# The first six groups of edges gather raw rows of x; GpSimd's constants move to VectorE and ScalarE

## The chip, the cores and the metric

One core of one Trainium2 chip runs the program. The metric is the device time of one execution in microseconds (us), as the median of several executions. Five engines work from queues of their own: TensorE (PE; PEld is its weight load), VectorE (DVE), ScalarE (ACT), GpSimd (POOL) and SyncE (SP, which here issues transfers). Each engine runs its instructions in the order written and waits on semaphores that the others raise.

## The reference, cut to what matters

```python
# x: (3125, 256); src, dst: (53125,) sorted by dst; edge_weight: (53125,)
h = layernorm(x)                                   # per row, no scale or shift
support = h @ weight
msgs = support[src] * edge_weight[:, None]
x = x + segment_sum(msgs, dst, 3125) + bias
y = layernorm(x)
logits = y @ Wg + bg                               # 8 experts, the best 2 taken
w = softmax(top2(logits))
x = x + sum over the chosen e of w_e * (gelu(y @ W1[e] + b1[e]) @ W2[e] + b2[e])
```

The kernel sums the weighted, normalised rows of a node's edges first and multiplies by `weight` afterwards, which is the same by linearity.

## The kernel before

**Head.** The 3125 rows of x are loaded into `x_sb` in five chunks by SP (L455). VectorE takes mean and variance of each row (L1181, L1134, L1182), ScalarE the root (L773), VectorE the scales (`scales`, L1137 to L1144), ScalarE writes the normalised rows to `xn_sb` (L781), and SP stores them to `xn_d` in device memory (L460). In the same stretch the edge lists arrive as `e_int`, `xe_int` and `we_f` (one row of 512 edges for each of 104 groups), PE turns them (`columns`, L910) and VectorE copies them out (`table`, L1172) as `src_t`, `ew_t`, `rel_t`: for group n and column c, a partition's source row, weight and place. VectorE then works out `before_i`, a count that is zero for these inputs and skips a general path on every engine, and raises `s_tables` (L1206). GpSimd spends the head on constants: ramps and fills for the routing, the cleared accumulator `acc` (six fills, L652) and `s_const` at their end (L653).

**Edge loop.** A group is 512 edges: four columns of 128 edges. For each column GpSimd issues one indirect transfer that fetches 128 rows of `xn_d` into a place of the ring `G` (`gather_groups`, L670 to L677). The ring `G` and the selection ring `S` hold 8 groups, so group n may be fetched when PE has used group n - 8 (`main.used`). For each group VectorE makes `S`, which has the edge's weight where the edge's destination lies in a window of 48 nodes (`marks`, L1250, and `weigh`, L1256); PE multiplies `G` by `S` into one of two places of `ps_agg` (`group`, L952); VectorE adds that to `acc` at the window's base (`add`, L1215). The first eight groups' `S` are made in one stretch (L1262 to L1265). While the first pairs of groups run, ScalarE and VectorE also split the first two experts' weights into a high and a low part (`SPLIT_AT`, L805 and L1284).

**Nodes and experts.** When a chunk of nodes has all its edges, PE multiplies its sums by the GNN weight, VectorE adds x and bias and normalises, the experts are chosen, and GpSimd sends the rows to the experts' tiles in `y_d` by indirect transfers (`send`, L679). SP has filled the tiles with blank rows from the tile `fill` (`fill_paced`, L491), paced by `main.used`. From then on PE alternates between expert tiles (L1056, L1071) and the remaining groups of edges, in an order written out in the table `PAIRS_AT`. Gathers and sends are one queue on GpSimd: `for c, a, z in zip(CHUNKS, [0] + SEND_AT, SEND_AT)` (L721). After the last group GpSimd fetches kept results (L703) and, in the last sweep, adds tiles to the result (L718).

Where GpSimd's gathers begin is set by these lines:

```python
pool.wait_ge(s_tables, 1)                                              # L655
n_pre = pool.value_load(before_i[0:1, 0:1], min_val=0, max_val=NWIN)   # L656
pool.wait_ge(s_xn_rows, 32 * NC)                                       # L657: all of xn_d is stored
```

Of the kernel before, what the change touches and what calls it, by code (L numbers as in the profile page):

```python
# [84 lines left out]
def gnn_moe_layer(nc, x, src, dst, edge_w, w_gnn, b_gnn, w_gate, b_gate, w1, b1, w2, b2, out):  # L85
# [35 lines left out]
    ACC_PARTS = 6  # L121
    NA = N + WIN + -(N + WIN) % (ACC_PARTS // KD)
# [101 lines left out]
    with ExitStack() as ctx:  # L224
# [11 lines left out]
        iota_x = sb("iota_x", [128, X])  # L236
# [4 lines left out]
        thr = sb("thr", [128, X, TPE])  # L241
# [36 lines left out]
        ve, sq, nwt, rstd, nmr = (sb(n, [P, NB]) for n in ("ve", "sq", "nwt", "rstd", "nmr"))  # L278
        guess = sb("guess", [P, NB], i32)
# [33 lines left out]
        with ExitStack() as early:  # L313
            x_sb = sb("x_sb", [P, NB, D], f32, early)
            xn_sb = sb("xn_sb", [P, NB, D], f32, early)
            e_int, xe_int = (sb(n, [NG, GE], i32, early) for n in ("e_int", "xe_int"))
            e_f, xe_f, we_f, rel_f = (sb(n, [NG, GE], f32, early) for n in ("e_f", "xe_f", "we_f", "rel_f"))
            base_f = sb("base_f", [NG, 4], f32, early)
        parts.append(weight_parts(1))
# [22 lines left out]
        s_const, s_edge_zero, s_xn_rows, s_xn = sem("s_const"), sem("s_edge_zero"), sem("s_xn_rows"), sem("s_xn")  # L342
# [7 lines left out]
        s_first = sem("s_first")  # L350
# [99 lines left out]
        def _(sp):  # L450
# [30 lines left out]
            sp.wait_ge(s_const, 1)  # L481
            for k in range(STILL):
                sp.dma_start(r_d[k][KEPT[k] * T:(KEPT[k] + 1) * T, :].rearrange("(h p) d -> p h d", p=128),
                             fill[:, :, 0:D]).then_inc(s_none, 16)
# [4 lines left out]
            sp.dma_start(b2_bc[:, :, :], b2.partition_broadcast(128)).then_inc(s_b2, 16)  # L489

# [111 lines left out]
        def _(pool):  # L602
            own = Order(pool, s_pool).own

            def ramp(to, pattern, base=0, step=0):
                own(pool.iota(to, pattern, base=base, channel_multiplier=step, allow_small_or_imprecise_dtypes=True))

            pool.memset(we_f[:, :], 0.0).then_inc(s_edge_zero, 1)
            own(pool.memset(ident[:, :], 0.0))
            own(pool.affine_select(out=ident[:, :], in_=ident[:, :], compare_op=ALU.not_equal, fill=1.0,  # L610
                                   base=0, pattern=[[-1, 128]], channel_multiplier=1))
            pool.sem_inc(s_ident, 1)
            own(pool.memset(ones[:, :], 1.0))
            own(pool.affine_select(out=tri[:, :], in_=ones[:, :], compare_op=ALU.is_gt, fill=0.0,
                                   base=0, pattern=[[1, 128]], channel_multiplier=-1))
            ramp(iota_w[:, :], [[1, 128]])
            ramp(iota_x[:, :], [[1, X]])
            ramp(iota_mx[:, :], [[1, X]], base=-X)
            ramp(thr[:, :, :], [[0, X], [T, TPE]])
            ramp(thr_w[:, :], [[WIN, NWIN]])  # L620
            ramp(slot_ph[:, :], [[128, TH]], step=1)
            ramp(pad_i[:, :], [[128, TH]], base=N, step=1)
            ramp(room_row[:, :], [[ROOM * T, X]])
            ramp(run[:, :], [[ROOM * T, X]])
            ramp(room_tile[:, :], [[ROOM, X]], base=STILL)
            ramp(limit[:, :, :], [[T, STILL], [ROOM * T, X]], base=T)
            ramp(kept_to[:, :, :], [[T, STILL], [ROOM * T, X]], base=T)
            own(pool.memset(kept_to[:, STILL - 1, VISITS[AHEAD]:VISITS[AHEAD] + 1], 0.0))
            ramp(to_kept[:, :, :], [[-T, STILL], [-(ROOM - 1) * T, X]])
            ramp(spill[:, :], [[ROOM * T, X]], base=STILL * T)  # L630
            own(pool.memset(to_spill[:, :], float((STILL - 1) * T)))
            for k in range(0, NTR, RINGT):
                n = min(RINGT, NTR - k)
                ramp(place_i[:, k:k + n], [[1, n]])
            for v in (AHEAD, NV):
                ramp(slot_tab[:, v - AHEAD, :], [[128, TH]], base=first_rows(v).start, step=1)
            for c in CHUNKS:
                ramp(node_row[:, c.a:c.z], [[1, c.blocks]], base=c.first, step=c.blocks)
            ramp(flat(pos_i[:, :, :]), [[1, 2 * NB]], base=SPARE - P * 2 * NB, step=2 * NB)
            ramp(flat(kept_i[:, :, :]), [[0, 2 * BLOCKS]])  # L640
            own(pool.memset(yr[:, :, :, :], 0.0))
            own(pool.memset(fill[:, :, :], 0.0))
            for h in range(TH):
                ramp(fill[:, h, D:D + 1], [[1, 1]], base=N + 128 * h, step=1)
            for c in CHUNKS[:-1]:
                own(pool.memset(chunk_end[:, c.index:c.index + 1], float(c.first + c.nodes)))
            for k in range(2):
                own(pool.memset(scx[k][:, 0:SHX], 0.0))
            flat_acc, width = flat(acc[:, :, :]), KD * NA // ACC_PARTS
            assert width * ACC_PARTS == KD * NA  # L650
            for i in range(ACC_PARTS):
                own(pool.memset(flat_acc[:, i * width:(i + 1) * width], 0.0))  # L652
            pool.sem_inc(s_const, 1)  # L653
# [4 lines left out]
            with pool.If(n_pre):  # L658
                with pool.Fori(0, n_pre) as ps:
# [19 lines left out]
            def send(c):  # L679
# [3 lines left out]
                if c is s.chunks[0]:  # L683
                    pool.wait_ge(s_fill[s.index], filled(s))
                pool.sem_inc(s_go, 1)
# [62 lines left out]
        def _(act):  # L748
# [10 lines left out]

            edge_rows(e_int, dst, s_dst, True)  # L760
            edge_rows(xe_int, src, s_src, True)
            act.wait_ge(s_edge_zero, 1)

            nc.scalar.activation(sq[0:NG, NB - 1:NB], we_f[:, 0:1], ACT.Sqrt).then_inc(s_first, 1)
            act.wait_ge(s_first, 1)
            edge_rows(we_f, edge_w, s_weights, False)
# [3 lines left out]
            for c in range(NC + 1):  # L770
# [9 lines left out]
                for b in range((c - 1) * CB, c * CB):  # L780
                    nc.scalar.activation(xn_sb[:, b, :], x_sb[:, b, :], ACT.Identity, bias=nmr[:, b:b + 1],  # L781
                                         scale=rstd[:, b:b + 1]).then_inc(s_xn, 1)
            act.wait_ge(s_low, 1)
            nc.scalar.activation(rel_f[:, :], e_f[:, :], ACT.Identity, bias=base_f[:, 3:4], scale=1.0).then_inc(s_rows, 1)

# [42 lines left out]
            act.wait_ge(s_const, 1)  # L828
# [77 lines left out]
        def _(pe):  # L906
# [3 lines left out]
            def columns(k, rows):  # L910
                for c in range(GT):
                    last = nc.tensor.transpose(banks[k][:, c * NG:(c + 1) * NG], rows[:, c * 128:(c + 1) * 128],
                                               ident[0:NG, 0:NG])
# [17 lines left out]
            pe.wait_ge(s_const, 1)  # L931
# [20 lines left out]
            def group(u, j):  # L952
# [3 lines left out]
                pe.wait_ge(main.gathered[n % NR], (n // NR + 1) * 16 * GT)  # L956
# [49 lines left out]
            def rank(c):  # L1006
                pe.wait_ge(ch.mask, c.index + 1)
# [118 lines left out]
        def _(dve):  # L1126
# [4 lines left out]
            def aggregate(a, z, seen):  # L1131
                for b in range(a, z):
                    need(seen[b - a])
                    last = mark(V.bn_aggr(mv[:, b, :], bn[:, b, :]))  # L1134
                need(last)

            def scales(a, z):  # L1137

                own(V.reciprocal(nwt[:, a:z], sq[:, a:z]))
                own(V.tensor_tensor(nwt[:, a:z], nwt[:, a:z], ve[:, a:z], ALU.mult))  # L1140
                own(V.tensor_tensor(nwt[:, a:z], nwt[:, a:z], sq[:, a:z], ALU.add))
                own(V.reciprocal(rstd[:, a:z], nwt[:, a:z]))
                V.scalar_tensor_tensor(out=nmr[:, a:z], in0=mv[:, a:z, 0], scalar=-1.0, in1=rstd[:, a:z],
                                       op0=ALU.mult, op1=ALU.mult).then_inc(s_scale, 1)  # L1144
# [27 lines left out]
            def table(k):  # L1172
                to = (src_t, ew_t, rel_t)[k]
                dve.wait_ge(s_cols, (1, 2, 4)[k])
                return V.tensor_copy(to[:, :, :], banks[k][:, 0:GT * NG].rearrange("p (c g) -> p g c", g=NG))

            for c in range(NC + 1):
                if c < NC:
                    a, z = c * CB, (c + 1) * CB
                    dve.wait_ge(s_x[c], 32)  # L1180
                    aggregate(a, z, [mark(V.bn_stats(bn[:, b, :], x_sb[:, b, :])) for b in range(a, z)])  # L1181
                    V.tensor_scalar(ve[:, a:z], mv[:, a:z, 1], EPS, 0.25, ALU.add, ALU.mult).then_inc(s_var, 1)  # L1182
                if c >= 1:
                    dve.wait_ge(s_root, c)
                    scales((c - 1) * CB, c * CB)
            lowest()
            for k in range(2):
                own(table(k))
            dve.wait_ge(s_const, 1)
# [37 lines left out]
            with dve.If(n_pre):  # L1227
                with dve.Fori(0, n_pre) as ps:
# [56 lines left out]

            def pairs(a, z):
                for u in range(a, z):
                    group(u, 0)
                    group(u, 1)
                    for step in SPLIT_AT.get(u, ()):  # L1290
# [28 lines left out]
            def choose(c):  # L1319
# [11 lines left out]
                def best(logit, m, i, j):  # L1331
                    own(V.tensor_reduce(cut(m), cut(logit), AX.X, ALU.max))
                    own(V.tensor_tensor(cut(cand), cut(logit), bc(m), ALU.is_equal))
                    own(V.scalar_tensor_tensor(out=cut(cand), in0=cut(cand), scalar=float(-X), in1=bx(iota_x),
# [68 lines left out]
            def sweep_bounds():  # L1403
# [4 lines left out]
                own(V.tensor_tensor(cmp[:, :, :], thr[:, :, :], cnt[:, :].unsqueeze(2).to_broadcast([128, X, TPE]), ALU.is_lt))  # L1408
# [41 lines left out]
            for c in SETS[0].chunks:  # L1450
                u = COMPLETE[c.index]
                pairs(done, u)
                if c.index == 0:
                    dve.wait_ge(s_small, 16 * 4)
# [200 lines left out]
```

## Time and profile before

| | us |
|---|---|
| median of 3 executions | 861.54 (861.53 to 866.06) |
| the profiled execution | 864.61 |
| its span in the trace | 862.9 |
| PE busy in the span | 711.1 |
| POOL busy | 589.7 |
| DVE busy | 485.2 |
| ACT busy | 346.2 |

The profiled execution lies 3.1 us above the median, and 1.7 us of it are outside the span. Times in the rows are microseconds from the span's start. A gather's row is the time in which GpSimd works on issuing it; the transfer itself is a DMA that lands later. "Idle before" is the time between an instruction and the one ahead of it on the same engine, with what ended it; "issue" means that nothing which the profile shows was waited for.

### The profile page before, as it was taken

Reading aid. Unit: us, or ns where it says so; the run is one execution under the profiler, and the core shown is the slowest. Engines: PE = TensorE matmul, PEld = TensorE weight load, DVE = VectorE, ACT = ScalarE, POOL = GpSimd, SP = SyncE. Lnnn points to the kernel's source line nnn. Section 1 sums busy time; section 2 is a strip of 40 time slices with the busy share of each in tenths; the row PEclk is TensorE's granted clock in tenths of the full one; section 3 lists DMA queues with packets and bytes.
Section 4 is the critical chain, followed back from the end, with each engine's and each line's share of the span. In section 5 each row is a group of like instructions: output and inputs, shape, how many; then the busy total and the mean of one; then the engine's idle time right before and its main releaser. Section 6 shows DMA issues by size and latency. Waiting matters only on the chain.

```text
span 862.9 us, 15449 instructions
## 1 busy us (share of the span) xinstructions
PE 711.1 (82%) x5265; PEld 697.7 (81%) x5265; DVE 485.2 (56%) x1331; ACT 346.2 (40%) x629; POOL 589.7 (68%) x608
## 2 busy tenths in 40 slices
PE   0067678877199899997799999999999997899990
PEld 0067668876199899997799999899999897799990
DVE  6514312343334458775236888753667798858870
ACT  4202000101034426452244656554556674457760
POOL 7477777777677777777777777777777846143353
PEclk9999999998589889997899999999999999899996
DMA  8897784697378866985679799886777874748742
GB/s 237 254 362 202 207 231 115 174 286 214 113 217 258 255 193 227 274 265 153 185 235 291 220 289 280 273 252 197 257 228 229 264 241 141 259 91 240 209 92 24
DMA packets 113920, 188.34 MB, mean 218 GB/s; under 512 B 13674, under 2 KB 85805, under 8 KB 113712
## 3 DMA queue, kind: packets, MB, share of 16 engines
q0 software_dynamic: 27168, 69.05, 28.1%
q1 hardware_dynamic: 54796, 67.31, 26.1%
q10 hardware_dynamic: 31876, 50.97, 19.0%
q8 instruction: 43, 0.70, 0.3%
q14 instruction: 37, 0.30, 0.1%
HBM read 134.27 MB, written 53.01 MB: 217 GB/s over the span
## 4 chain that ended last, share of the span: by engine, by line
PE 45%; DMA 18%; POOL 14%; issue 10%; DVE 6%; ACT 2%; POOLq 2%; SPq 0%; DVEq 0%; ACTq 0%
PE ps_agg L928 17%; PE ps_o L1071 12%; PE ps_h L1056 10%; POOL G L676 10%; DMA G<-xn_d,src_t 9%; DMA result<-osw,add_i 6%; POOL y_d L688 2%; PE ps_m L985 2%; DMA x_sb<-in_x 1%; PE ps_y L1042 1%; PE ps_y L985 1%; PE ps_g L994 1%; POOL acc L703 1%; DVE h_lo L1506 1%; DMA yg<-y_d 1%
## 5 line engine op out<-in xcount | busy, mean ns | idle before, releaser
L676 POOL DMA_INDIRECT G<-xn_d,src_t x416 | 430.0, 1034 | 138.4 <-issue 107.6
L928 PE MATMUL ps_agg<-S,G 128*128 128x48 f32 x1664 | 252.5, 317 | 58.1 <-DMA G<-xn_d,src_t 55.3
L928 PEld LDWEIGHTS ps_agg<-S,G 128*128 128x128 f32 x1664 | 249.4, 237 | 62.8 <-issue 55.5
L847 ACT ACTIVATE hf<-ps_h,b_t 128x256 f32<-128x256 f32 x264 | 110.4, 469 | 226.0 <-PE ps_h L1056 214.3
L1056 PE MATMUL ps_h<-y_hi,w_hi 128*128 128x256 f32 x528 | 152.0, 288 | 1.9 <-DVE y_lo L1500 1.6
L1056 PE MATMUL ps_h<-y_hi,w_lo 128*128 128x256 f32 x528 | 148.9, 282 | 0.0
L1056 PE MATMUL ps_h<-y_lo,w_hi 128*128 128x256 f32 x528 | 148.1, 281 | 0.0
L1506 DVE TENSOR_TENSOR h_lo<-hf,h_hi 128x512 fp32r<-128x512 f32 x132 | 90.8, 693 | 85.5 <-ACT h_hi L850 82.7
L1252 DVE TENSOR_TENSOR S<-iota_w,rel_t 128x192 f32<-128x192 f32 x104 | 36.6, 358 | 175.1 <-PE ps_agg L928 169.4
L1284 DVE TENSOR_TENSOR w_lo<-w_raw,w_hi 128x1024 fp32r<-128x1024 f32 x104 | 124.9, 1224 | 0.7 <-ACT w_hi L805 0.4
L805 ACT ACTIVATE w_hi<-w_raw 128x1024 fp32r<-128x1024 f32 x104 | 101.9, 1048 | 50.3 <-PE ps_agg L928 50.3
L1071 PE MATMUL ps_o<-w_hi,h_hi 128*128 128x256 f32 x528 | 118.1, 307 | 4.2 <-DVE ost L1510 4.2
L1071 PE MATMUL ps_o<-w_lo,h_hi 128*128 128x256 f32 x528 | 110.3, 292 | 0.0
L1071 PE MATMUL ps_o<-w_hi,h_lo 128*128 128x256 f32 x528 | 109.6, 290 | 0.0
L1056 PEld LDWEIGHTS ps_h<-y_hi,w_hi 128*128 128x128 f32 x528 | 100.6, 190 | 3.4 <-issue 3.3
L1056 PEld LDWEIGHTS ps_h<-y_lo,w_hi 128*128 128x128 f32 x528 | 100.5, 190 | 0.2
L1056 PEld LDWEIGHTS ps_h<-y_hi,w_lo 128*128 128x128 f32 x528 | 100.2, 190 | 0.0
L1071 PEld LDWEIGHTS ps_o<-w_hi,h_hi 128*128 128x128 f32 x528 | 86.2, 202 | 4.4 <-DVE ost L1510 4.4
L1071 PEld LDWEIGHTS ps_o<-w_lo,h_hi 128*128 128x128 f32 x528 | 86.5, 201 | 0.0
L1071 PEld LDWEIGHTS ps_o<-w_hi,h_lo 128*128 128x128 f32 x528 | 85.9, 199 | 0.0
L850 ACT ACTIVATE h_hi<-hf 128x512 fp32r<-128x512 f32 x132 | 83.4, 632 | 4.2
L688 POOL DMA_INDIRECT y_d<-yr,pos_i x50 | 53.9, 1078 | 25.9 <-issue 14.6
(200 smaller groups left out, 602.9 us busy)
## 6 DMA issues: line engine op xcount, KB each, us to landing
w_raw<-in_L_ffn_W ACTq DMA_DIRECT2D x48, 1024.0 KB, 6.5
y_d<-fill SPq DMA_DIRECT2D x30, 388.5 KB, 6.9
yg<-y_d SPq DMA_DIRECT2D x35, 259.0 KB
y_d<-fill SPq DMA_DIRECT2D x32, 259.0 KB
G<-xn_d,src_t POOLq DMA_INDIRECT x416, 3.2
y_d<-fill SPq DMA_DIRECT2D x48, 129.5 KB, 3.2
w_raw<-in_L_ffn_W SPq DMA_DIRECT2D x4, 1024.0 KB, 13.6
r_d<-ost SPq DMA_DIRECT2D x12, 256.0 KB, 6.2
```

The source lines that it names most:

```text
L676: pool.indirect_dma_start(G[:, k, :], None, xn_d, bass.IndirectOffsetOnAxis(src_t[:, n, c:c + 1], 0)).then_inc(main.gathered[n % NR], 16)
L688: pool.indirect_dma_start(y_d, bass.IndirectOffsetOnAxis(pos_i[:, j, c.a + b:c.a + b + 1], 0), yr[:, c.index % 2, b, :], None).then_inc(ch ...
L805: nc.scalar.activation(hi, raw, ACT.Copy).then_inc(done, 1)
L847: nc.scalar.activation(hf[:, j % 2, m, :], ps_h[:, j % 2, m * T:(m + 1) * T], ACT.Gelu, bias=b1_t[:, e * KH + c:e * KH + c + 1]).then_inc( ...
L850: nc.scalar.activation(h_hi[:, 2 * j:2 * j + 2, :], hf[:, j % 2, :, :], ACT.Copy).then_inc(q.h_hi, 1)
L928: return nc.tensor.matmul(ps_agg[:, k // GT % 2, m * WIN:(m + 1) * WIN], G[:, k, m * 128:(m + 1) * 128], S[:, k, :], start=start, stop=stop)
L985: last = nc.tensor.matmul(place[0:P, 0:D], v[:, m, b - c.a, :], wn_sb[:, m, :], start=(m == 0), stop=(m == KD - 1))
L1056: last = nc.tensor.matmul(ps_h[:, j % 2, m2_ * T:(m2_ + 1) * T], a[:, m, c * 128:(c + 1) * 128], b[:, m, :], start=(n == 0), stop=(n == le ...
L1071: last = nc.tensor.matmul(ps_o[:, h * D:(h + 1) * D], a[:, c, h * 128:(h + 1) * 128], b[:, c, :], start=(c == 0 and n == 0 and h == 0), st ...
L1252: return mark(V.tensor_tensor(S[:, n % NR * GT:(n % NR + 1) * GT, :], iota_w[:, 0:WIN].unsqueeze(1).to_broadcast(shape), rel_t[:, n, :].un ...
L1284: V.tensor_tensor(lo, raw, hi.bitcast(f32), ALU.subtract).then_inc(done, 1)
L1506: V.tensor_tensor(h_lo[:, js, :], hf[:, j % 2, :, :], h_hi[:, js, :].bitcast(f32), ALU.subtract).then_inc(q.h_split, 1)
```

## The change

**Early gathers.** A new transfer at the head of ScalarE's queue loads the source indices of groups 0 to 5 straight into `src_t` (128 partitions x 6 groups x 4 indices). GpSimd waits for it alone (`s_early`) and then issues the 24 gathers of these groups from the raw input `x`, ahead of its wait for `s_tables` and `xn_d`. The groups are normalised where they lie in the ring, two groups (8 columns) at a time: VectorE takes their statistics (`raw_stats`), ScalarE the root (`raw_root`), VectorE the scales (`raw_scales`), and ScalarE rewrites the eight columns of `G` (`raw_normalise`). PE waits for that (`s_fit`) in groups 0 to 5 and for the gather in later ones. So that an edge's index can be loaded with 4 neighbours together, edge j of a group now sits at partition j // 4, column j % 4, and PE turns every fourth column.

**Constants.** GpSimd makes only `iota_w`, `slot_ph`, a small part of `we_f` and one blank column. VectorE makes `ident`, `thr_w` and `chunk_end` before its first chunk of x; the rest (51 instructions) is a generator, `constants`, of which one step runs after each group from the third on; `s_const` comes at its end, and `s_blank` (the tile `fill`) after the first step. ScalarE clears `acc`. SP's three transfers from `fill` to `r_d` move behind the loads of the second expert's weights and of `b2`, and wait for `s_blank`.

On GpSimd, at its start. Before (the last of the constants, then the load of `before_i`):

```order
L642 MEMSET fill 128x518
L606 IOTA fill 128x1 x2
L646 MEMSET chunk_end 1x1 x7
L648 MEMSET scx 128x4 x2
L652 MEMSET acc 128x1058 x6
L656 TENSOR_LOAD before_i
```

Now:

```order
L616 IOTA iota_w 128x128
L616 IOTA slot_ph 128x2
L620 MEMSET we_f 8x123
L621 MEMSET blank 128x1
L628 DMA G<-in_x,src_t 128x256 x24
L632 TENSOR_LOAD before_i
```

The constants are gone, and 24 gathers stand ahead of the load that waits for `s_tables`; the run of gathers from `xn_d` behind it is 24 shorter.

On VectorE, between the chunks of x and `before_i` (whose end is `s_tables`). Before:

```order
L1167 TENSOR_TENSOR base_f<-base_f 104x1
L1175 CAST src_t<-ps_h 128x416
L1175 COPY ew_t<-ps_h 128x416
L1191 COPY base_r<-ps_m 1x104
L1192 TENSOR_REDUCE span<-ps_m 1x1
```

Now:

```order
L1244 TENSOR_TENSOR base_f<-base_f 104x1
L1214 BN_STATS raw_bn<-G 128x6 x8
L1196 BN_AGGR raw_mv<-raw_bn 128x2 x8
L1216 TENSOR_SCALAR raw_ve<-raw_mv 128x8
L1252 CAST src_t<-ps_h 128x392
L1252 COPY ew_t<-ps_h 128x416
L1201 RECIPROCAL raw_nwt<-raw_sq 128x8
L1202 TENSOR_TENSOR raw_nwt<-raw_nwt,raw_ve 128x8
L1203 TENSOR_TENSOR raw_nwt<-raw_nwt,raw_sq 128x8
L1204 RECIPROCAL raw_rstd<-raw_nwt 128x8
L1205 SCALAR_TENSOR_TENSOR raw_nmr<-raw_mv,raw_rstd 128x8
L1269 COPY base_r<-ps_m 1x104
```

The statistics and the scales of the first two raw groups, 22 instructions, stand ahead of `s_tables`.

On ScalarE, from `rel_f` (the last work of the head) to the first weight split. Before:

```order
L781 ACTIVATE xn_sb<-x_sb,nmr,rstd 125x256 x10
L784 ACTIVATE rel_f<-e_f,base_f 104x512
L789 TENSOR_LOAD before_i
L789 ISA x2
L790 COMPARE_AND_BRANCH
```

Now:

```order
L777 ACTIVATE rel_f<-e_f,base_f 104x512
L768 ACTIVATE raw_sq<-raw_ve 128x8
L773 ACTIVATE G<-G,raw_nmr,raw_rstd 128x256 x8
L783 ACTIVATE acc<-blank 128x1058 x6
L789 TENSOR_LOAD before_i
```

The first two raw groups and the six clears stand here; the other four raw groups (two roots, 16 columns) follow directly ahead of the weight splits.

```diff
+    RAW, RAW_BATCH = 6, 2
 # SyncE
-            sp.wait_ge(s_const, 1)
-            for k in range(STILL): sp.dma_start(r_d[k]..., fill[:, :, 0:D]).then_inc(s_none, 16)
             load_raw(sp, 1, 1)
             load_raw(sp, 1, 2)
             sp.dma_start(b2_bc[:, :, :], b2.partition_broadcast(128)).then_inc(s_b2, 16)
+            sp.wait_ge(s_blank, 1)
+            for k in range(STILL): sp.dma_start(r_d[k]..., fill[:, :, 0:D]).then_inc(s_none, 16)
 # GpSimd
-            pool.memset(we_f[:, :], 0.0).then_inc(s_edge_zero, 1)
...
-                own(pool.memset(flat_acc[:, i * width:(i + 1) * width], 0.0))
-            pool.sem_inc(s_const, 1)
+            own(pool.memset(we_f[last_rows:NG, LAST:GE], 0.0))
+            own(pool.memset(blank[:, :], 0.0))
+            pool.sem_inc(s_base, 1)
+            pool.wait_ge(s_early, 16)
+            for n in range(RAW):
+                for c in range(GT):
+                    pool.indirect_dma_start(G[:, n * GT + c, :], None, x,
+                                            bass.IndirectOffsetOnAxis(src_t[:, n, c:c + 1], 0)).then_inc(main.gathered[n], 16)
             pool.wait_ge(s_tables, 1)
...
-            for c, a, z in zip(CHUNKS, [0] + SEND_AT, SEND_AT):
+            for c, a, z in zip(CHUNKS, [RAW] + SEND_AT, SEND_AT):
 # ScalarE
+            act.dma_start(src_t[:, 0:RAW, :], src[0:RAW * GE].rearrange("(g p c) -> p g c", p=128, c=GT)).then_inc(s_early, 16)
             edge_rows(e_int, dst, s_dst, True)
...
+            def raw_root(n):
+                act.wait_ge(s_raw_var, n + 1)
+                nc.scalar.activation(raw_sq[:, at], raw_ve[:, at], ACT.Sqrt).then_inc(s_raw_root, 1)
+            def raw_normalise(n):
+                act.wait_ge(s_raw_scale, n + 1)
+                for k in range(n * RAW_BATCH * GT, (n + 1) * RAW_BATCH * GT):
+                    nc.scalar.activation(G[:, k, :], G[:, k, :], ACT.Identity, bias=raw_nmr[:, k:k + 1],
+                                         scale=raw_rstd[:, k:k + 1]).then_inc(s_fit, 1)
             nc.scalar.activation(rel_f[:, :], e_f[:, :], ACT.Identity, bias=base_f[:, 3:4], scale=1.0).then_inc(s_rows, 1)
+            raw_root(0)
+            raw_normalise(0)
+            for i in range(ACC_PARTS):
+                nc.scalar.activation(flat_acc[...], blank[:, :].to_broadcast([128, width]), ACT.Copy).then_inc(s_clear, 1)
...
-            act.wait_ge(s_const, 1)
+            for n in range(1, RAW // RAW_BATCH):
+                raw_root(n)
+                raw_normalise(n)
 # TensorE
+                if n < RAW:
+                    pe.wait_ge(s_fit, (n + 1) * GT)
+                else:
+                    pe.wait_ge(main.gathered[n % NR], (n // NR + 1) * 16 * GT)
 # VectorE
+            def raw_stats(n):
+                for g in range(n * RAW_BATCH, (n + 1) * RAW_BATCH):
+                    dve.wait_ge(main.gathered[g], 16 * GT)
+                    seen += [mark(V.bn_stats(raw_bn[:, k, :], G[:, k, :])) for k in range(g * GT, (g + 1) * GT)]
+                aggregate(raw_mv, raw_bn, a, z, seen)
...
             lowest()
+            raw_stats(0)
             for k in range(2):
                 own(table(k))
-            dve.wait_ge(s_const, 1)
+            raw_scales(0)
...
-            marked = [marks(n) for n in range(NR)]
-            for n in range(NR):
-                weigh(n, marked[n])
+            for a, z in ((0, NR // 2), (NR // 2, NR)):
+                marked = [marks(n) for n in range(a, z)]
+                for n in range(a, z):
+                    weigh(n, marked[n - a])
+                if a == 0:
+                    raw_stats(1)
+            raw_scales(1)
...
                 for u in range(a, z):
                     group(u, 0)
+                    if u + 2 < RAW // RAW_BATCH: raw_stats(u + 2)
+                    else: next(consts, None)
                     group(u, 1)
+                    if u + 2 < RAW // RAW_BATCH: raw_scales(u + 2)
+                    else: next(consts, None)
```

## Rows read from the trace of the kernel before

**Rows 1.** The page: the chain that ended last by engine, and the gathers' group.

```profile
PE 45%; DMA 18%; POOL 14%; issue 10%; DVE 6%; ACT 2%; POOLq 2%; SPq 0%; DVEq 0%; ACTq 0%
...
L676 POOL DMA_INDIRECT G<-xn_d,src_t x416 | 430.0, 1034 | 138.4 <-issue 107.6
```

**Rows 2.** Waits of POOL: engine, line, waited for; us in total, times, longest.

```profile
POOL G L676 <- issue: 107.6, 315, 11.9
...
POOL G L676 <- PE ps_agg L928: 30.8, 101, 0.3
```

**Rows 3.** Windows: busy time (and count) of each engine, PE clock, DMA share, GB/s.

```profile
500.00:600.00 100.00, 98.00 (x825) 97.47 (x825) 66.46 (x173) 49.39 (x88) 77.45 (x74) 0.98 0.85 257
```

**Rows 4.** Timeline of POOL: start, length, instruction, idle before it and its releaser.

```profile
19.48 0.98 POOL L652 MEMSET acc<- 128x1058 f32 x1
32.41 1.28 POOL L676 DMA_INDIRECT G<-xn_d,src_t  x1 [11.95 <-issue]
33.99 3.52 POOL L676 DMA_INDIRECT G<-xn_d,src_t  x1 [0.31 <-issue]
...
65.44 1.01 POOL L676 DMA_INDIRECT G<-xn_d,src_t  x1 [0.30 <-issue]
...
642.33 0.95 POOL L676 DMA_INDIRECT G<-xn_d,src_t  x1 [0.30 <-issue]
```

**Rows 5.** The chain that ended last, ahead of the first gather: start, length, what.

```profile
27.94 3.34 DMA xn_d<-xn_sb
...
31.50 0.90 issue
```

**Rows 6.** DMA issues: tensor, queue, count, size, us from issue to landing.

```profile
b_in<-in_L_ffn_b SPq DMA_DIRECT2D x1, 32.0 KB, 3.1
...
wg_sb<-in_L_ffn_Wg SPq DMA_DIRECT2D x1, 8.0 KB, 10.4
```

**Rows 7.** Windows of the head while x is loaded (columns as in rows 3).

```profile
4.00:6.00 2.00, 0.00 (x0) 0.00 (x0) 0.00 (x0) 1.45 (x2) 1.37 (x10) 1.00 1.10 287
...
8.00:10.00 2.00, 0.00 (x0) 0.00 (x0) 1.66 (x11) 0.73 (x2) 1.35 (x10) 1.00 1.03 240
```

**Rows 8.** Timeline of DVE in the head (columns as in rows 4).

```profile
8.58 0.43 DVE L1134 BATCH_NORM_AGGREGATE mv<-bn 125x2 f32<-125x6 f32 x5
...
12.94 1.73 DVE L1181 BATCH_NORM_STATS2 bn<-x_sb 125x6 f32<-125x256 f32 x5 [0.21 <-DMA x_sb<-in_x]
...
23.27 0.17 DVE L1143 SCALAR_TENSOR_TENSOR nmr<-mv,rstd 125x5 f32<-125x5 f32 x1
...
26.64 0.25 DVE L1191 COPY base_r<-ps_m 1x104 f32<-1x104 f32 x1
...
29.64 0.14 DVE L1205 CAST before_i<-span 1x1 int32<-1x1 f32 x1
...
32.28 2.24 DVE L1252 TENSOR_TENSOR S<-iota_w,rel_t 128x192 f32<-128x192 f32 x8 [1.75 <-issue]
...
34.44 2.23 DVE L1259 TENSOR_TENSOR S<-S,ew_t 128x192 f32<-128x192 f32 x8
```

**Rows 9.** Timeline of ACT, the last ten normalised blocks of x.

```profile
22.55 5.02 ACT L781 ACTIVATE xn_sb<-x_sb,nmr,rstd 125x256 f32<-125x256 f32 x10 [0.44 <-DVE nmr L1143]
```

**Rows 10.** Timeline of PE, two groups of edges (16 matmuls each) in one piece.

```profile
61.18 7.37 PE L928 MATMUL ps_agg<-S,G 128*128 128x48 f32 x32 [1.95 <-DMA G<-xn_d,src_t]
```

**Rows 11.** Timeline of DVE and POOL, where VectorE works beside gathers.

```profile
136.10 1.22 DVE L1296 TENSOR_TENSOR xr<-xr,bias_bc 125x1024 f32<-125x1024 f32 x1
136.51 1.63 POOL L676 DMA_INDIRECT G<-xn_d,src_t  x1 [0.30 <-issue]
...
158.42 0.17 DVE L1152 TENSOR_SCALAR nwt<-guess 125x4 int32<-125x4 int32 x1
...
158.70 0.95 POOL L676 DMA_INDIRECT G<-xn_d,src_t  x1 [0.30 <-PE ps_agg L928]
158.82 0.16 DVE L1155 SCALAR_TENSOR_TENSOR sq<-sq,ve 125x4 f32<-125x4 f32 x1
```

More of the change, by code:

```diff
@@ L318, in gnn_moe_layer @@
             base_f = sb("base_f", [NG, 4], f32, early)
+            raw_bn, raw_mv = sb("raw_bn", [128, RAW * GT, 6], f32, early), sb("raw_mv", [128, RAW * GT, 2], f32, early)
+            raw_ve, raw_sq, raw_nwt, raw_rstd, raw_nmr = (
+                sb(n, [128, RAW * GT], f32, early) for n in ("raw_ve", "raw_sq", "raw_nwt", "raw_rstd", "raw_nmr"))
+            count = sb("count", [128, 2 * NB], f32, early)
         parts.append(weight_parts(1))
@@ L489, in _ @@
             sp.dma_start(b2_bc[:, :, :], b2.partition_broadcast(128)).then_inc(s_b2, 16)
+            sp.wait_ge(s_blank, 1)
+            for k in range(STILL):
+                sp.dma_start(r_d[k][KEPT[k] * T:(KEPT[k] + 1) * T, :].rearrange("(h p) d -> p h d", p=128),
+                             fill[:, :, 0:D]).then_inc(s_none, 16)
             def fill_paced(s, e):
@@ L623, in _ @@
[L623 to L649, printed above, removed]
@@ L658, in _ @@
             with pool.If(n_pre):
+                for n in range(RAW):
+                    pool.wait_ge(main.gathered[n], 16 * GT)
+                pool.wait_ge(s_fit, RAW_BATCH * GT)
                 with pool.Fori(0, n_pre) as ps:
@@ L1132, in aggregate, with scales @@
+            def aggregate(to, of, a, z, seen):
                 for b in range(a, z):
                     need(seen[b - a])
-                    last = mark(V.bn_aggr(mv[:, b, :], bn[:, b, :]))
+                    last = mark(V.bn_aggr(to[:, b, :], of[:, b, :]))
                 need(last)
[L1137 to L1144, printed above, removed]
+            def scales(mean_var, quarter, root, turn, by, shift_by, a, z):
+                own(V.reciprocal(turn[:, a:z], root[:, a:z]))
+                own(V.tensor_tensor(turn[:, a:z], turn[:, a:z], quarter[:, a:z], ALU.mult))
+                own(V.tensor_tensor(turn[:, a:z], turn[:, a:z], root[:, a:z], ALU.add))
+                own(V.reciprocal(by[:, a:z], turn[:, a:z]))
+                return V.scalar_tensor_tensor(out=shift_by[:, a:z], in0=mean_var[:, a:z, 0], scalar=-1.0, in1=by[:, a:z],
+                                              op0=ALU.mult, op1=ALU.mult)
@@ L1288, in pairs @@
                     group(u, 0)
+                    if u + 2 < RAW // RAW_BATCH:
+                        raw_stats(u + 2)
+                    else:
+                        next(consts, None)
                     group(u, 1)
+                    if u + 2 < RAW // RAW_BATCH:
+                        raw_scales(u + 2)
+                    else:
+                        next(consts, None)
                     for step in SPLIT_AT.get(u, ()):
@@ L1453, in _ @@
                 if c.index == 0:
+                    assert next(consts, "none left") == "none left"
                     dve.wait_ge(s_small, 16 * 4)
```

130 lines of the change are left out of this document (93 added, 37 removed).

## The prediction

> **What bounds the kernel now.** I read the page's chain first [rows 1]. PE has 45% of it, which looks like a kernel bound by PE; but the gathers' group has 416 issues of 1034 ns on GpSimd. The waits of GpSimd come next [rows 2]: 101 waits for a ring place, none over 0.3 us, and everything else is the fixed 0.3 us between two issues, apart from one idle time of 11.9 us. The timeline shows that one at the start [rows 4]: GpSimd's last constant ends at 20.46, its first gather starts at 32.41, and from there a gather goes out every 1.25 us (0.95 + 0.30) until the last one at 642.33. So GpSimd's queue of gathers and sends runs with hardly a pause for 610 us, and where it begins decides when each later group can be summed. PE is nearly full late in that stretch too, 98.00 of 100 us [rows 3]. The two go side by side there: PE's tiles are placed between groups, and both would begin earlier if the first groups came earlier. Nothing in that stretch is tied to a time of its own.
>
> What holds the first gather: the chain shows the last store of `xn_d` landing at 31.28 and the gather 1.13 us later [rows 5]. Close behind is `s_tables`, raised when VectorE ends `before_i` at 29.78 [rows 8]; GpSimd still has to load that number and branch, so the gather follows it by at most 2.63 us.
>
> **What is taken off.** The 25th gather, the first one of group 6, starts at 65.44 [rows 4]. In the new order 24 gathers run while GpSimd was making constants or idle, and the 25th is the first that waits for `s_tables` and `xn_d`. Its new start gives the gain.
>
> When is GpSimd free for it? The index load is 768 pieces of 16 bytes. The nearest rows are two small loads with many pieces: 64 pieces landed in 3.1 us, 256 pieces behind larger loads in 10.4 us [rows 6]. Issued at about 0.9, it lands between 4 and 11; I take 6, nearer the first, since nothing is queued ahead of it. Then 24 x 1.25 = 30 us: GpSimd is free at 36 (34 to 41).
>
> **What is added ahead of `s_tables`.** VectorE now does the first raw statistics and scales in that chain: 8 statistics at 1.73 / 5 = 0.35 [rows 8] are 2.8, 8 aggregates at 0.43 / 5 are 0.7, one small instruction 0.2, five for the scales at 0.17 are 0.9; together 4.6 us. ScalarE's root for them fits between, beside the two table copies.
>
> The early gathers also share the DMA engines with the load of x, which fills them: share 1.10 at 287 GB/s, 1.03 at 240 GB/s [rows 7]. The 24 gathers move 24 x 128 KB = 3.15 MB. If all of it pushes x back, the delay is 3.15 MB / 240 GB/s = 13 us; if x's load has slack, nothing. The gathers ask for 128 KB in 1.25 us, 105 GB/s, two fifths of what is there, from about 6 us on. VectorE waits for x up to the third chunk at 12.94 [rows 8] and not after it, so part of a delay of the later chunks is hidden. I take 5 us.
>
> So `s_tables` comes at 29.8 + 4.6 + 5 = 39.4, and the 25th gather at 39.4 + 2.6 = 42.0. The store of `xn_d` gives 32.4 + 5 = 37.4 and up to 3 more for contention, GpSimd's own queue 36 plus a load and a branch: both earlier.
>
> **Blocked gathers.** The second gather takes 3.52 instead of 0.95 [rows 4], since VectorE's sixteen instructions on `S` (32.28 to 36.67) run beside it [rows 8]. A gather that starts in a 1.22 us VectorE instruction with two SBUF inputs takes 1.63 and ends 0.82 after it [rows 11]. Now the sixteen stand as two blocks of eight (2.2 us each) with the second raw statistics between; each holds one gather for part of its length, 2 us in all (0 to 4.4).
>
> The Trainium skill ("SBUF — State Buffer", Who interferes with whom) infers that a tensor_tensor does not hold up descriptor generation, as it takes only the read side of the port that VectorE and GpSimd share. By that the 2 us would be nothing and the time 838; the row of 1.63 speaks against it.
>
> **What is hidden, and by what.** Groups 2 to 5 are normalised later than their gathers. Group 10 is the first to need a late one's ring place (group 2). GpSimd is there at 42 + 2 + 4 x 5 = 64. ScalarE: scales 0 end 3.1 us before `s_tables` (26.64 to 29.78 is what follows them [rows 8]), at 36; 8 columns at 0.5 [rows 9] are 4; six clears, priced by GpSimd's 0.98 each [rows 4], 6; it then waits for the second scales, behind VectorE's second block, at about 50, and 8 more columns end at 55. PE needs 7.37 / 2 = 3.7 for a group [rows 10], so group 2 is used at about 58: six us to spare, and more for later groups, as PE needs 3.7 where GpSimd supplies one in 5. Each us beyond that would cost one. VectorE's 51 constants (49 at 0.17 or so, and two fills) lie between groups where it waits for PE anyway; SP's moved `r_d` transfers are wanted only after the last group, and the fills of `y_d` behind them in SP's queue over 100 us later. GpSimd's dropped constants save nothing by themselves; they had ended at 20.46.
>
> **Sum.** The 25th gather moves from 65.44 to 42.0, with 2 us lost behind it: 44.0, a gain of 21.4. With no delay of x and no blocked gather it would be 28; with 13 us and 4.4 us, 11. The profiled execution (864.61, span 862.9) lies 3.1 above the median of 861.54; from it the sum is 843.2, from the median 840. I forecast the median: **840 us**, with 833 to 846 for this case.
>
> **Rivals.**
> The early load is crowded: x's load loses the full 13 us. For: the DMA share of 1.0 and over [rows 7]. Against: the gathers ask for two fifths and part is hidden. `s_tables` at 47.4, gain 13.4: 848.
>
> VectorE's constants hold up the gathers: if each of the 51 blocked a gather for its own length, 8.3 + 0.5 + 1.8 = 10.6 us: 851. Against: at 158.42 a small tensor_scalar ends just ahead of a gather and two-input instructions run within it, and it takes 0.95 [rows 11].
>
> The ring starves: the second raw scales or the clears come so late that group 10 waits. It decides from six us of delay; ten more than I count would cost four to eight: 846.
>
> The start doesn't carry through: PE's tile stretch is bound by PE alone [rows 3] and something other than groups sets its start. Then about 861. Against: GpSimd never waits for a ring place for more than 0.3 us [rows 2], which it would if PE were the later one.
>
> Slower: the gathers hold up VectorE. In the head some 22 of VectorE's chained instructions have two SBUF inputs and ten more are small tensor_scalar or copies; until now GpSimd was only filling tiles beside them. If each waited for the end of a running gather, 32 x 0.95 = 30 us would go into `s_tables`, against the 21.4 gained: 870. It decides from 23 such waits. Against: a two-input instruction of 0.16 starts at 158.82, in the middle of a gather of 158.70 to 159.65, and isn't late [rows 11].
>
> This is where the Trainium skill speaks against the change ("SBUF — State Buffer", Who interferes with whom): VectorE and GpSimd share one port pair as an exclusive lock, and whoever is second waits for the whole instruction. Taken to the letter, that is this rival; the row at 158.82 doesn't bear it out for a gather that has already begun.
>
> **Chances.** The forecast 0.72, the crowded load 0.11, blocked by constants 0.05, the starved ring 0.04, no carry-through 0.04, slower 0.04. Faster by over 0.5% (4.3 us, about what a measurement of this kernel can tell from no change) are the first four: 0.92; the same 0.04; slower 0.04. The range of 8 in 10 takes in the crowded load and the bounds of the delay: 833 to 850.
>
> **What would show it.** Right: 24 gathers from raw x start at about 6 and end near 36; the next gather starts at about 42, released by `s_tables`; gathers then go out every 1.25 us with no wait for PE over 0.3 us; the last gather starts near 621; the rest of the trace is the old one, moved by 21. Wrong: VectorE's chunks of x standing over 3 us apart (crowded load), waits of GpSimd for PE at groups 10 to 13 (ring), gathers of over 1.2 us beside small constants, or a gap between the last gather and the end that has grown.

## The result, and the profile after

| | before | after |
|---|---|---|
| median of the runs, us | 863.8 (4 runs, 861.53 to 867.33) | 838.57 (4 runs, 838.38 to 839.33) |
| ratio | 1 | 0.9706, 95% interval 0.9664 to 0.9748 |
| profiled execution / its span, us | 864.61 / 862.9 | 838.46 / 836.4 |
| 25th gather starts, us | 65.44 [rows 4] | 39.31 |
| last gather of `G` starts, us | 642.33 [rows 4] | 618.52 |

The kernel is 25.2 us faster by the medians and 26.5 by the spans. The forecast was 840, in a range of 833 to 850.

The timeline of GpSimd (POOL) after the change shows where the time came from. Columns: start, length, instruction, and in brackets the idle time before it and what ended it.

```profile
7.10 1.16 POOL L628 DMA_INDIRECT G<-in_x,src_t  x1 [5.37 <-DMA src_t<-in_src]
...
36.18 0.95 POOL L628 DMA_INDIRECT G<-in_x,src_t  x1 [0.30 <-issue]
39.31 0.95 POOL L655 DMA_INDIRECT G<-xn_d,src_t  x1 [2.18 <-issue]
...
45.57 1.13 POOL L655 DMA_INDIRECT G<-xn_d,src_t  x1 [0.30 <-issue]
47.01 1.04 POOL L655 DMA_INDIRECT G<-xn_d,src_t  x1 [0.30 <-issue]
...
59.63 0.95 POOL L655 DMA_INDIRECT G<-xn_d,src_t  x1 [0.30 <-PE ps_agg L931]
...
172.80 1.00 POOL L669 DMA_INDIRECT y_d<-yr,pos_i  x1 [0.30 <-issue]
...
618.52 0.95 POOL L655 DMA_INDIRECT G<-xn_d,src_t  x1 [0.30 <-issue]
```

Read it against [rows 4]. The 24 raw gathers fill the stretch in which GpSimd made constants or stood idle, and the 25th gather starts 26.1 us sooner. From there the pace of 1.25 us is the old one. The first send of `y_d` stood in the trace of before here:

```profile
198.94 1.01 POOL L688 DMA_INDIRECT y_d<-yr,pos_i  x1 [0.30 <-issue]
```

That is 133.50 us behind its 25th gather; after, 172.80 - 39.31 = 133.49. In that stretch VectorE makes the 51 moved constants of the edge loop (the last at 98.3), and they cost GpSimd nothing that shows in this distance. The last gather keeps 23.8 of the 26.1 us; the stretch behind it is 2.7 us shorter than before (836.4 - 618.52 = 217.9, and 862.9 - 642.33 = 220.6), which no step of the change explains. In the other runs below it lies between 212 and 221. The waits of GpSimd (us in total, times, longest) answer [rows 2]:

```profile
POOL G L655 <- issue: 89.4, 287, 2.2
...
POOL G L655 <- PE ps_agg L931: 32.0, 105, 0.3
```

The long idle time has shrunk from 11.9 to 2.2 us, and the waits for a ring place are still 0.3 us each, the distance between two issues. PE now has 53% of the chain that ended last, 45% before [rows 1]; as this share lies between 43 and 61% in the runs below, with no like order of the times, nothing is built on it:

```profile
PE 53%; DMA 14%; DVE 11%; issue 10%; POOL 6%; POOLq 2%; ACT 2%; DVEq 1%; SPq 0%; ACTq 0%
```

VectorE's timeline shows what was added ahead of `s_tables` (which is raised behind `before_i`), and one thing that was not foreseen.

```profile
22.36 1.73 DVE L1258 BATCH_NORM_STATS2 bn<-x_sb 125x6 f32<-125x256 f32 x5 [1.02 <-DMA x_sb<-in_x]
...
28.45 2.71 DVE L1214 BATCH_NORM_STATS2 raw_bn<-G 128x6 f32<-128x256 f32 x8 [0.15 <-DVE base_f L1244]
31.08 0.63 DVE L1196 BATCH_NORM_AGGREGATE raw_mv<-raw_bn 128x2 f32<-128x6 f32 x8
...
36.99 0.14 DVE L1283 CAST before_i<-span 1x1 int32<-1x1 f32 x1
...
45.52 1.16 DVE L1331 TENSOR_TENSOR S<-iota_w,rel_t 128x192 f32<-128x192 f32 x4 [7.64 <-issue]
46.60 1.16 DVE L1338 TENSOR_TENSOR S<-S,ew_t 128x192 f32<-128x192 f32 x4
```

`s_tables` comes at 37.13, 7.35 us later than the 29.78 of before. The last chunk of x is 3.0 us late (22.36; it was 19.32 before), and the raw statistics and scales add the other 4.3. But then VectorE stands idle for 7.64 us before its first window, where it had 1.75 [rows 8], and nothing that the profile shows ends that time. PE waits for this window:

```profile
47.06 7.03 PE L931 MATMUL ps_agg<-S,G 128*128 128x48 f32 x32 [7.99 <-DVE S L1338]
56.51 28.07 PE L931 MATMUL ps_agg<-S,G 128*128 128x48 f32 x128 [2.42 <-ACT G L773]
```

PE reaches group 2 at 56.51, and its first column of four is done a quarter of 3.52 us later, at 57.4. With that the ring place of group 10's first gather (59.63) is free: 2.2 us to spare.

### The profile page after: what moved, and what is told of

Read it like the earlier page. It is cut to its first block, busy times and chain, and to the rows that moved or that the text cites. A ratio compares the mean times of both kernels' runs of the same rounds, so it can differ in the third digit from the quotient of the medians.

```text
span 836.4 us, 15564 instructions
## 1 busy us (share of the span) xinstructions
PE 708.7 (85%) x5265; PEld 696.8 (83%) x5265; DVE 508.1 (61%) x1457; ACT 364.7 (44%) x662; POOL 574.5 (69%) x555
## 4 chain that ended last, share of the span: by engine, by line
PE 53%; DMA 14%; DVE 11%; issue 10%; POOL 6%; POOLq 2%; ACT 2%; DVEq 1%; SPq 0%; ACTq 0%
PE ps_agg L931 21%; PE ps_o L1078 13%; PE ps_h L1063 12%; DMA result<-osw,add_i 6%; DMA G<-xn_d,src_t 5%; POOL G L655 2%; PE ps_m L990 2%; DMA x_sb<-in_x 2%; POOL y_d L669 2%; PE ps_y L1049 1%; PE ps_g L999 1%; PE ps_y L990 1%; DVE w_lo L1368 1%; DVE raw_bn L1214 1%; DVE h_lo L1601 1%
## 5 line engine op out<-in xcount | busy, mean ns | idle before, releaser
L655 POOL DMA_INDIRECT G<-xn_d,src_t x392 | 407.7, 1040 | 121.4 <-issue 89.4
L931 PE MATMUL ps_agg<-S,G 128*128 128x48 f32 x1664 | 252.4, 318 | 27.7 <-DMA G<-xn_d,src_t 16.3
```

Source lines behind the costliest of these rows:

```text
L655: pool.indirect_dma_start(G[:, k, :], None, xn_d, bass.IndirectOffsetOnAxis(src_t[:, n, c:c + 1], 0)).then_inc(main.gathered[n % NR], 16)
L931: return nc.tensor.matmul(ps_agg[:, k // GT % 2, m * WIN:(m + 1) * WIN], G[:, k, m * 128:(m + 1) * 128], S[:, k, :], start=start, stop=stop)
```

## The experiments

Three theories were weighed first. A, the prediction's: the time follows the start of the gathers from `xn_d`, and each early group is worth its four gathers of 1.25 us. B: what pays is that GpSimd's constants are gone. C: PE is the bound behind the head, so that GpSimd's lead doesn't count in full.

**raw0: the moved constants alone, no early gathers.**

```diff
-    RAW, RAW_BATCH = 6, 2
+    RAW, RAW_BATCH = 0, 2
...
-            act.dma_start(src_t[:, 0:RAW, :], src[0:RAW * GE].rearrange("(g p c) -> p g c", p=128, c=GT)).then_inc(s_early, 16)
...
-            raw_root(0)
-            raw_normalise(0)
...
-            raw_stats(0)
...
-            raw_scales(0)
```

> No group gathers raw rows; the constants stay where the change put them. Theory A (the time follows the start of the gathers from xn_d, and each group fetched ahead of it is worth four issues of 1.25 us): VectorE's chunks of x are 3.3 us apart again, s_tables comes at about 29.8, the first gather at about 32.4, and the time is that of the kernel before, 861 (858 to 864). Theory B (the constants taken off GpSimd are what pays): most of the gain stays, 839 to 848.

Measured: 864.09 against 866.34 beside it, ratio 0.9978 (0.9945 to 1.0011). GpSimd has nothing to do until `s_tables` and `xn_d`:

```profile
33.90 1.24 POOL L652 DMA_INDIRECT G<-xn_d,src_t  x1 [32.17 <-issue]
```

Its idle time grew from 11.95 to 32.17 us and the first gather came no sooner than at 32.41 [rows 4]. B falls. The run keeps the new order of the edges too, so that is not the source of the gain either.

**raw2, raw4, raw8: two, four and eight early groups** (the changed kernel has six; in raw2 the second batch's statistics go with it).

```diff
-    RAW, RAW_BATCH = 6, 2
+    RAW, RAW_BATCH = 8, 2
```

> Two groups (8 gathers) are raw. Theory A: the first gather from xn_d starts at about 37.5, since the first statistics still stand ahead of s_tables; before, the ninth gather started at 45.3, so the gain is near 8 and the time 853 to 856. Theory B: 839 to 848, the same as with no raw group.

> Four groups (16 gathers) are raw. Theory A: the first gather from xn_d at about 39, the 17th of before was at 55.5: gain 16.5, time 845 (843 to 848). Theory C (PE has become the bound behind the head, so that GpSimd's lead no longer counts): the same as with six groups, 838 to 840.

> All eight places of the ring are raw. Theory A: GpSimd is busy with early gathers until 47.3, later than s_tables (37), so the first gather from xn_d starts at about 48.5; before, the 33rd started at 77.4: gain 29, time 835 to 836. Theory C or a starved ring (group 8 needs the place of group 0, which PE finished at 50.7 with six raw groups): no gain over six groups, 838 to 841.

| early groups | next gather starts | same gather before | sooner by | last gather starts (before: 642.33) | time, us | ratio to before |
|---|---|---|---|---|---|---|
| 2 | 39.03 (9th) | 45.32 | 6.3 | 641.17 | 857.74 (one run) | |
| 4 | 39.11 (17th) | 55.45 | 16.3 | 626.46 | 845.21 | 0.9778 (0.9723 to 0.9833) |
| 6 | 39.31 (25th) | 65.44 | 26.1 | 618.52 | 838.57 | 0.9706 (0.9664 to 0.9748) |
| 8 | 49.08 (33rd) | 77.36 | 28.3 | 624.73 | 840.45 | 0.9719 (0.967 to 0.9767) |

Up to six groups each step of two makes the start some 10 us sooner, and the measured times follow it, within what their intervals can tell: those of four and six groups overlap a little. Two groups were run once, and there the last gather is only 1.2 us sooner than before; that a lead of two groups reaches the end is not shown. (With two and four the start is that of `s_tables`, which the raw statistics and the sharing with x delay there too.) With eight it ends. GpSimd of raw8:

```profile
46.82 1.11 POOL L628 DMA_INDIRECT G<-in_x,src_t  x1 [0.31 <-issue]
49.08 0.94 POOL L655 DMA_INDIRECT G<-xn_d,src_t  x1 [1.15 <-PE ps_agg L931]
```

The eight groups fill the ring, and the 33rd gather waits for PE, which starts at 47.75. It goes out only 0.5 us ahead of the changed kernel's (49.60). The rest is lost behind it: in this trace the fourth batch on ScalarE pushes back the weights' split that VectorE and then PE wait for (ScalarE starts it at 73.03, in the changed kernel at 65.39). VectorE's and PE's timelines of raw8:

```profile
74.10 2.36 DVE L1368 TENSOR_TENSOR w_lo<-w_raw,w_hi 128x1024 fp32r<-128x1024 f32 x2 [5.05 <-ACT w_hi L805]
```

```profile
76.95 7.06 PE L931 MATMUL ps_agg<-S,G 128*128 128x48 f32 x32 [5.42 <-DVE acc L1295]
...
166.83 10.49 PE L931 MATMUL ps_agg<-S,G 128*128 128x48 f32 x48
```

From there PE is the later one: at 166.83 it runs three groups in one piece, where in the changed kernel it waits for each one's gather (PE's timeline of after):

```profile
160.82 3.62 PE L931 MATMUL ps_agg<-S,G 128*128 128x48 f32 x16 [0.64 <-DMA G<-xn_d,src_t]
164.91 3.62 PE L931 MATMUL ps_agg<-S,G 128*128 128x48 f32 x16 [0.47 <-DMA G<-xn_d,src_t]
168.91 3.62 PE L931 MATMUL ps_agg<-S,G 128*128 128x48 f32 x16 [0.38 <-DMA G<-xn_d,src_t]
```

So raw8's second round of sends starts at 200.39, 4.7 us later than after's 195.73. A holds up to six groups and C describes the eighth.

**delay40: the 25th gather held back.** Forty fills of an unused tile stand between GpSimd's early gathers and its wait for `s_tables`.

```diff
+            for _ in range(40):
+                own(pool.memset(idle_t[:, :], 0.0))
             pool.wait_ge(s_tables, 1)
```

> The changed kernel with 40 fills of an unused 128x128 tile on GpSimd between the 24 early gathers and the wait for s_tables, at 0.3 us each some 12 us. Theory A: the first gather from xn_d moves from 39.3 to about 50.3 and the time rises by the same 11 us, 848 to 851. Theory C (PE bounds the stretch behind the head and GpSimd's lead has room): under 4 us, 839 to 843.

Measured: 849.97, ratio 0.9805 (0.9755 to 0.9854). GpSimd of delay40:

```profile
49.44 0.95 POOL L658 DMA_INDIRECT G<-xn_d,src_t  x1 [1.83 <-issue]
...
628.28 0.95 POOL L658 DMA_INDIRECT G<-xn_d,src_t  x1 [0.30 <-issue]
```

The gather is 10.1 us later than after's 39.31, the last one 9.8 later than 618.52, and the time 0.9805 - 0.9706 = 0.0099 of 865, 8.6 us, give or take some 6 by the two intervals. What GpSimd loses at the head reaches its last gather nearly whole. C had forecast 839 to 843; the interval of this run begins at 844, so for the changed kernel C falls.

**late: the first raw statistics and scales behind `s_tables`.**

```diff
-            raw_stats(0)
             for k in range(2):
                 own(table(k))
-            raw_scales(0)
...
             dve.sem_inc(s_tables, 1)
+            raw_stats(0)
             own(table(2))
+            raw_scales(0)
```

> The changed kernel with the first raw statistics and scales behind s_tables on VectorE. Theory A: s_tables comes 4.3 us earlier, at 32.8, but GpSimd is busy with early gathers until 37.1 and still has to load before_i, so the first gather from xn_d moves from 39.3 to 38.3 at best: gain 1, time 837.5. If the ring starves, since groups 0 and 1 are normalised later: 840 or more.

Measured: 836.42, ratio 0.9684 (0.9642 to 0.9726); `s_tables` at 33.25 instead of 37.13, so that the statistics and scales cost 3.9 us there. The first gather from `xn_d` follows the early ones without a pause, at 37.59, 1.7 us sooner. The intervals of this kernel and the changed one overlap.

**loads: the second expert's loads later.** SP's loads of its weights and of `b2` wait for the blank fill tile.

```diff
-            load_raw(sp, 1, 1)
-            load_raw(sp, 1, 2)
-            sp.dma_start(b2_bc[:, :, :], b2.partition_broadcast(128)).then_inc(s_b2, 16)
             sp.wait_ge(s_blank, 1)
+            load_raw(sp, 1, 1)
+            load_raw(sp, 1, 2)
+            sp.dma_start(b2_bc[:, :, :], b2.partition_broadcast(128)).then_inc(s_b2, 16)
```

> The changed kernel with SP's loads of the second expert's weights and of b2 behind the wait for s_blank, so that these 3 MB no longer run beside the start of the edge loop. VectorE's unexplained idle time ahead of its first instruction on S (7.6 us, beside an instruction fetch) should fall to 2 to 3 if the fetch was held up by that traffic, and stay at 7 to 8 if not. The time stays within 2 us of 838.6 in both cases by theory A, as GpSimd's start doesn't move.

Measured: 835.8 in one run. VectorE's idle time ahead of its first window is 7.78 us, not less: this traffic is not its cause. The last gather starts at 616.17. One run can't separate 835.8 from 838.6.

**quiet: nothing else on the DMA engines there.** All of SP's loads behind the store of `xn_d` and `b_in` wait for the blank tile.

```diff
+            sp.wait_ge(s_blank, 1)
             load_raw(sp, 0, 1)
             load_raw(sp, 0, 2)
...
-            sp.wait_ge(s_blank, 1)
             for k in range(STILL):
```

> SyncE's loads that follow the store of the rows of x (both experts' weights, the biases, the GNN's weight and the rows of x for the output: 4.5 MB or so) wait until VectorE has blanked the fill tile, which it does behind the first windows. In the changed kernel VectorE stood idle 7.64 us ahead of its first window, with nothing in the profile that it waits for, and packets of the instruction queues ran in those microseconds beside 329 GB/s of other traffic. Theory D (the code that it fetches behind the skipped branch queues with these loads): the idle time falls to 2 us or less, as without early gathers (1.73), the first window is made at about 40, TensorE starts 5 us earlier than at 47.1, and the ring has some 7 us to spare. Theory E (the length of the code or its place is what costs): the idle time stays at 7 to 9 us. For the whole time the prediction's theory says no change by either (835 to 841): the gathers are bound by GpSimd's issue from 39.3 on, and the weights of the first expert are not needed before 100 us. It loses if something needs one of the late loads: then the first wait for w_raw or wn_sb shows it.

Measured: 840.34 in one run. VectorE of quiet, and then the DMA queues from 38 to 46 us (packets, MB, share of 16 engines), first of the changed kernel, then of quiet:

```profile
41.93 1.16 DVE L1331 TENSOR_TENSOR S<-iota_w,rel_t 128x192 f32<-128x192 f32 x4 [4.16 <-issue]
```

```profile
q1 hardware_dynamic: 1927, 2.04, 86.3%
q0 software_dynamic: 198, 0.56, 20.1%
q8 instruction: 1, 0.02, 0.9%
q14 instruction: 2, 0.02, 0.8%
```

```profile
q0 software_dynamic: 246, 0.68, 30.6%
q14 instruction: 3, 0.02, 1.1%
q8 instruction: 1, 0.02, 0.8%
```

The same few instruction packets run in both. Without SP's 2.04 MB beside them the idle time is 4.16 instead of 7.64 us, so about half of it goes with that traffic. The other 4 us stay, above raw0's 1.73, so neither D nor E has it alone. PE starts at 43.47, 3.6 us sooner, and the gathers don't move (25th at 39.20, first send at 173.09): PE's start is not the bound at six groups.

**late_loads and after_again: the two small edits together, beside the changed kernel.** The diff of late_loads is that of late and of loads together; after_again is the changed kernel.

> Two edits together, each tried alone: the first raw statistics and scales behind the signal that releases GpSimd (836.42 alone), and the loads of the second expert behind the blank fill tile (835.8 alone). If the gathers' start sets the time: first gather from xn_d at 37.6, 1.7 us ahead of the changed kernel's 39.31, so 836 to 837 against 838.6. If TensorE's start at 47 already bounds GpSimd (its ring margin was 2.2 us), the 1.7 us are waited away at the ring and the time is that of the changed kernel within 0.3%.

> The changed kernel as it is, on the same chip and in the same rounds as the combination above, so that the two can be set side by side: 838 to 840, ratio 0.970 to the kernel before, first gather from xn_d at 39 and the idle time ahead of the first window 7 to 8 us again.

Measured side by side: late_loads 838.59 (0.9706, 0.9663 to 0.9749), after_again 838.71 (0.9693, 0.9666 to 0.9719). The 25th gather starts at 37.13 against 38.91, but the first send at 172.17 against 171.74. The 1.8 us are not lost at the ring (longest wait 0.34). GpSimd of late_loads between 66 and 89 us, leaving out all gathers under 1.2 us, has four long ones:

```profile
66.49 1.98 POOL L655 DMA_INDIRECT G<-xn_d,src_t  x1 [0.30 <-PE ps_agg L931]
...
73.93 1.24 POOL L655 DMA_INDIRECT G<-xn_d,src_t  x1 [0.30 <-PE ps_agg L931]
...
81.87 1.47 POOL L655 DMA_INDIRECT G<-xn_d,src_t  x1 [0.30 <-PE ps_agg L931]
...
88.80 1.77 POOL L655 DMA_INDIRECT G<-xn_d,src_t  x1 [0.30 <-PE ps_agg L931]
```

after_again has two there:

```profile
74.31 1.24 POOL L655 DMA_INDIRECT G<-xn_d,src_t  x1 [0.30 <-issue]
...
88.76 1.77 POOL L655 DMA_INDIRECT G<-xn_d,src_t  x1 [0.30 <-PE ps_agg L931]
```

Each of them begins within a pair of VectorE's 1024-wide `w_lo`. The excess over 0.95 is 2.66 us in the one and 1.11 in the other: 1.55 of the 2.2 us that late_loads loses between the two places (1.78 ahead, then 0.43 behind). How long a gather is held there depends on where in the pair it starts (see Blocked gathers below), and the shift of 1.8 us changed that. None of the versions measured here beats the changed kernel by more than the measurement tells.

## Why the prediction was right, and where it missed

**What bounds the kernel** held. GpSimd's queue of gathers, by its start, sets the time: raw0 (no sooner start, no gain), raw4 and delay40 (start and time move together) show it.

**Index load and early gathers.** Taken at 6 and 36; the first gather started at 7.10 and the last one ended at 37.13, each 1.1 us late.

**`s_tables`.** The 4.6 us of statistics and scales were 4.3. The sharing of the DMA engines with x was priced at 5 us between 0 and 13 and was 3.0; this is the largest part of the miss in the start. `s_tables` came at 37.13 and not 39.4, the 25th gather at 39.31 and not 42.0.

**Blocked gathers** was mis-sized: 2 us, and the trace has 0.3 (1.13 and 1.04 instead of 0.95 twice). The prediction let a gather wait for the rest of a whole block. What it had read from [rows 11], a gather that starts within one running two-input instruction and ends 0.82 us after it, was the better measure. The gather at 45.57 starts within the first instruction on `S` (45.52 to 45.88) and ends at 46.70; the one at 47.01 starts within a later one (46.87 to 47.22) and ends at 48.05. In the second block, at 51.04, no gather starts within an instruction that has more than 0.1 us left, and none is late. The long gathers beside `w_lo` read the same way. In the trace of after the first of this pair ends at 75.90, the gather at 76.71:

```profile
74.67 2.36 DVE L1368 TENSOR_TENSOR w_lo<-w_raw,w_hi 128x1024 fp32r<-128x1024 f32 x2
74.95 1.76 POOL L655 DMA_INDIRECT G<-xn_d,src_t  x1 [0.30 <-issue]
```

Over that whole trace, 107 gathers start within a tensor_tensor (an instruction with two input tiles) that has both inputs in SBUF, where the tiles lie, and over 0.2 us left; 98 of them end 0.79 to 0.86 us after it. Of the 22 that start within one with an input in PSUM, the memory of PE's sums (`ps_` in the rows), none is held. The Trainium skill ("SBUF — State Buffer", Who interferes with whom) infers that a tensor_tensor does not hold up descriptor generation; these rows, in which GpSimd's work on a gather waits for one, speak against it. The 392 gathers from `xn_d` take 407.7 us in that trace, 35 more than 392 x 0.95.

**The sum.** Start sooner by 2.7 and blocking less by 1.7 than forecast make 21.4 + 2.7 + 1.7 = 25.8; measured were 25.2 by the medians. That they agree so well is in part luck: 2.3 us of the lead were gone at the last gather, and the stretch behind it happened to be 2.7 us shorter. The time also came nearer to 840 than the gain to 21.4, because the kernel before, taken as 861.54, measured 863.8 in the comparison.

**The ring's margin** was wrong: six microseconds were counted, and 2.2 were there. GpSimd reached group 10 at 59.63 and not at 64, since it had started sooner and was blocked less. ScalarE's second batch, put at about 51 to 55, ran from 54.29 to 58.33, behind VectorE's idle 7.64 us, and PE used group 2 from 56.51 to 60.02, where the prediction had it used at 58. That 2.2 us were left at all is due to a detail that the prediction did not count: a ring place comes free with each column, not with the whole group. It cost nothing at six groups; at eight it is the end of the gain.

**The rivals.** The crowded load lost 3 us, not 13. The sign named for it, chunks of x over 3 us apart, could not tell: they start 2.6 to 3.4 us apart before and 3.3 to 4.5 after; what tells is the last chunk, 3.0 us later. VectorE's constants held nothing up (133.49 against 133.50 us). The ring did not starve. The start carried through.

The slower case, with GpSimd's gathers holding up VectorE, shows in small: a small tensor_scalar (one input tile) can wait for the end of a running gather. The same instruction twice, from the trace of after:

```profile
31.17 0.95 POOL L628 DMA_INDIRECT G<-in_x,src_t  x1 [0.30 <-issue]
31.74 0.37 DVE L1216 TENSOR_SCALAR raw_ve<-raw_mv 128x8 f32<-128x8 f32 x1
...
50.86 0.95 POOL L655 DMA_INDIRECT G<-xn_d,src_t  x1 [0.30 <-PE ps_agg L931]
50.96 0.17 DVE L1216 TENSOR_SCALAR raw_ve<-raw_mv 128x8 f32<-128x8 f32 x1
```

At 31.74 it ends with the gather, at 32.11; at 50.96, early in one, it is not held. In that trace 16 of the 17 tensor_scalars that start 0.2 to 0.45 us before a gather's end finish with it, and none of the 28 that start earlier in one (in after_again 16 of 22, and none of 30). Each loses 0.3 us at most, and this one delayed nothing ahead of `s_tables`, as VectorE's next step of the scales (33.04) stands behind two table copies. The two-input instructions of the head that started within a gather took 0.15 to 0.17, one at 20.56 in the gather of 19.88 to 20.83. (The eight raw statistics, 0.34 each beside gathers and 0.35 in [rows 8], have one input and are no test of this rival.) So the Trainium skill's rule of an exclusive lock (same section), taken to the letter for a whole gather, is not borne out there.

**What stays open.** Why VectorE stands idle before its first window is settled in part only: half goes with SP's traffic, and no run here separated the rest (the length of the code ahead, its place, the branch). Instruction packets run in that time, but that VectorE waits for them was not shown. Nor is it settled why the second gather of before was held for 3.52 us, to 0.84 after the last of sixteen instructions on `S`, and not only to the end of the one within which it started.

## What to carry to other kernels

Where an engine's queue runs without a pause for most of the time, look at what it does before its first useful entry, and find entries that need less than it waits for: here raw rows in place of normalised ones. Such a lead is worth its full length only as long as buffers and the next engine can take it; work out that margin from both sides, and expect the gain to stop there. Removing the engine's other work without giving it an earlier start pays nothing.

## What was not expected of the hardware

VectorE stood idle ahead of its first window for 6.8 to 9.6 us in every kernel with early gathers in which SP's loads for the first expert ran there, for 4.16 without those loads, and for 1.73 without early gathers; nothing in the profile ends that time. A gather that started within a tensor_tensor with both inputs in SBUF ended some 0.82 us after it (98 of 107 in the trace of after); one that started within a tensor_tensor with an input in PSUM was not held (22 of 22). In the other direction, a small tensor_scalar that started 0.2 to 0.45 us before the end of a gather ended with it (16 of 17 in after, 16 of 22 in after_again).
